# Local attention ahead of a fused layer: four PSUM banks for the first pair's squares, text statistics moved behind the first units, three banks and a VectorE sum at the end

**Profiler page.** One profiled execution on the slowest core, in us unless ns is written; L12 is line 12 of the kernel. 1 busy time (PEld: TensorE's weight loads), 2 busy tenths in 40 slices (PEclk: granted clock), 3 DMA queues, 4 the chain that ended last, 5 costly groups with the idle time before them and its releaser, 6 DMA issues. The chain is left out here.

```text
span 1456.4 us, 54430 instructions
## 1 busy us (share of the span) xinstructions
PE 1340.8 (92%) x20655; PEld 1206.8 (83%) x20655; DVE 1120.5 (77%) x2500; ACT 1080.0 (74%) x5823; POOL 804.3 (55%) x767
## 2 busy tenths in 40 slices
PE   3799999999999999999998578998999999969998
PEld 3699999999999999999998477887999999955665
DVE  3889999999999899999899567654667777764554
ACT  6899999999999999999993165554667767745554
POOL 4488888888888888888885414311800010022221
PEclk9999999999999999999999799999999999988999
DMA  7422222222222222222400040041100000003343
GB/s 224 150 90 89 89 90 89 89 90 89 89 89 89 89 90 89 89 90 92 155 3 2 20 98 2 3 175 32 30 31 31 2 31 30 31 30 77 87 97 87
DMA packets 83958, 107.37 MB, mean 74 GB/s; under 512 B 70466, under 2 KB 73538, under 8 KB 74562
## 3 DMA queue, kind: packets, MB, share of 16 engines
q1 hardware_dynamic: 83426, 101.99, 22.8%
q10 hardware_dynamic: 288, 2.10, 0.4%
HBM read 87.30 MB, written 18.87 MB: 73 GB/s over the span
## 5 line engine op out<-in xcount | busy, mean ns | idle before, releaser
L424 ACT ACTIVATE x_bank<-x_bank 128x64 f32<-128x64 f32 x2048 | 422.4, 266 | 41.1 <-PE x_bank L508 41.0
L424 ACT ACTIVATION_READ_ACCUMULATOR x_bank<-x_bank 128x1 f32 x2048 | 400.8, 217 | 0.0
L552 PE MATMUL v_bank<-w_v,pixel 128*128 128x128 f32 x2048 | 295.4, 288 | 9.0 <-DVE wv L703 5.1
L364 POOL TENSOR_TENSOR wv<-wv 128x1024 f32<-128x1024 f32 (+2 forms) x192 | 280.4, 1460 | 37.9 <-DVE wv L703 27.8
L545 PE MATMUL k_bank<-w_k,pixel 128*128 128x128 f32 x2048 | 280.3, 285 | 4.8 <-DVE kq L655 4.7
L552 PEld LDWEIGHTS v_bank<-w_v,pixel 128*128 128x128 f32 x2048 | 263.0, 198 | 18.1 <-DVE wv L703 15.6
L545 PEld LDWEIGHTS k_bank<-w_k,pixel 128*128 128x128 f32 x2048 | 257.5, 197 | 10.4 <-DVE kq L655 5.7
L414 ACT ACTIVATE pixel<-x_half 128x256 f32<-128x256 f32 x512 | 204.3, 527 | 5.8 <-DMA x_half<-in_x 5.8
L350 POOL TENSOR_TENSOR f<-pixel 128x1024 f32<-128x1024 f32 x64 | 151.3, 2364 | 97.8 <-ACT pixel L414 97.7
L703 DVE TENSOR_TENSOR wv<-v_bank,weight 128x512 f32<-128x512 f32 x256 | 173.3, 677 | 36.5 <-PE v_bank L552 31.2
L508 PE MATMUL x_bank<-centre,pixel 64*64 64x64 f32 x8192 | 157.2, 227 | 26.2 <-ACT x_bank L424 16.6
(11 more groups left out here) (195 smaller groups left out, 2458.5 us busy)
## 6 DMA issues: line engine op xcount, KB each, us to landing
x_half<-in_x SPq DMA_DIRECT2D x62, 1024.0 KB, 5.4
tokens_buffer<-h_scratch SPq DMA_DIRECT2D x1, 6144.0 KB, 18.3
h_scratch<-tokens_buffer SPq DMA_DIRECT2D x6, 1024.0 KB, 3.9
res<-h_scratch SPq DMA_DIRECT2D x32, 192.0 KB, 2.7
out<-final SPq DMA_DIRECT2D x32, 192.0 KB, 2.3
h_scratch<-tokens_buffer SPq DMA_DIRECT2D x2, 2048.0 KB, 15.9
x_half<-in_x ACTq DMA_DIRECT2D x2, 1024.0 KB, 6.6
h_scratch<-in_txt SPq DMA_DIRECT2D x1, 2048.0 KB, 11.1
```

The lines of the kernel that those rows point to most:

```text
L364: pool.tensor_tensor(s[:, 0:m], s[:, 0:m], s[:, m:2 * m], ALU.add).then_inc(agg_part, 1)
L424: last = act.activation(x_bank[img][:, n], x_bank[img][:, n], ACT.Square, accum_out=squares[slot % 2][:, group, img:img + 1])
L552: last = pe.matmul(v_bank[:, j, :], patches(slot, half, i, j), k.w_v[:], start=True, stop=True)
```

**Timings so far.**

| what | value |
|---|---|
| time, median of 3 runs | 1462.08 us (1459.28 to 1464.05) |
| time of the profiled execution | 1458.42 us |
| its span in the profile | 1456.4 us |
| mean granted clock of TensorE | 0.983 of full |
| busy over the span: TensorE, VectorE, ScalarE, GpSimd | 92%, 77%, 74%, 55% |

**Reference program.**

```python
x = features.reshape(b, c, h, s, w, s)                      # b 64, c 64, h = w = 16, s 4
reduce_feats = x.mean((3, 5)).reshape(b, c, hw).transpose(0, 2, 1)
unf = x.transpose(0, 1, 2, 4, 3, 5).reshape(b, c, hw, n).transpose(0, 2, 3, 1)   # n = 16 pixels a patch
q = _ln(reduce_feats, ln_q_w, ln_q_b) @ Wq.T                # one query a patch, 8 heads of 8
kv = _ln(unf, ln_kv_w, ln_kv_b) @ Wkv.T                     # a key and a value a pixel
attn = softmax(einsum('bhpd,bhpnd->bhpn', q * scale, k))
aggre = einsum('bhpn,bhpnd->bhpd', attn, v)                 # back to (b, hw, c)
h = reduce_feats + aggre @ proj_w.T + proj_b
...
h = concatenate([h, txt], axis=1)
h = h + tied_attention(_layernorm(h))
h = h + routed_feed_forward(_layernorm(h))
```

**Change tried.**

- Head, squares: for pair 0 the second quarter of each half is centred into the two `k_bank` banks, the first into `x_bank`; the weights are turned through `v_bank` and `a_bank` in place of `k_bank`. ScalarE squares all of pair 0 and takes its patch means before it reorders pair 1.
- Head, weights: only the key, value and query weights are turned before unit 0; the other six are turned between units 0 and 1, on TensorE and VectorE.
- Text: the 32 measurements are made in three batches (10, 11, 11) behind units 1, 2 and 3, the roots behind unit 4. Each text row is normalised on ScalarE later: none in units up to 5, two a unit in units 6 to 17, one a unit in units 18 to 57 (before: one a unit from unit 2 on).
- Tail: the values of units 62 and 63 go round three banks, `v_bank` and the two `x_bank`. The last unit's weighted values are added up by one VectorE reduction of 16 x 128 elements a row, and normalised by VectorE, in place of GpSimd's four additions and product; they come before the addition of unit 62's projected output (`finish`).

```diff
-        setup = SetupWeights(x, w, k, t, wv, [b[:].rearrange("p n c -> p (n c)") for b in k_bank])
+        setup = SetupWeights(x, w, k, t, wv, [v_bank[:].rearrange("p n c -> p (n c)"), a_bank])
+        def square_banks(r, half, part):
+            if r == 0 and part == 1:
+                return [b[:].rearrange("p n c -> p (n c)").rearrange("p (n c) -> p n c", c=64) for b in k_bank]
+            return x_bank
+        def squares_before(r, half, part):
+            done = 4 * r + 2 * half + part
+            return done - 1 if r == 0 else done
+        LATE = 2 * PAIRS - 2
+        def value_bank(u, i):
+            banks = [v_bank] + [b[:].rearrange("p n c -> p (n c)").rearrange("p (n c) -> p n c", c=P) for b in x_bank]
+            return banks[(4 * (u - LATE) + i) % 3] if u >= LATE else v_bank
+        def texts_normed(u):
+            return min(max(u - 5, 0), 12) * 2 + min(max(u - 17, 0), 40)
...
 # gpsimd
                         if unit_in(u - 2):
-                            sum_pixels(u - 2, half)
-                            normalise(u - 2, half)
+                            if u - 2 < 2 * PAIRS - 1:
+                                sum_pixels(u - 2, half)
+                                normalise(u - 2, half)
...
 # scalar
-                        if pair_in(r - 1):
-                            normalise_text(r - 1, half)
+                        for b in range(texts_normed(u - 1), texts_normed(u)):
+                            normalise_text(b)
...
-                over_pairs(body)
+                body(-2, -2 % RING)
+                for part in range(2):
+                    square_pixels(0, 0, 1, 1, part)
+                    square_pixels(0, 0, 1, 0, part)
+                patch_means(0, 0)
+                for i in range(4):
+                    reorder(1, 1, 0, i)
+                square_pixels(1, 1, 0, 1, 0)
+                affine_means(0)
+                square_pixels(1, 1, 0, 0, 0)
+                move_queries(0, 0)
+                reorder(1, 1, 1, 0)
+                reorder(1, 1, 1, 1)
+                square_pixels(1, 1, 0, 1, 1)
+                square_pixels(1, 1, 0, 0, 1)
+                reorder(1, 1, 1, 2)
+                reorder(1, 1, 1, 3)
+                over_pairs(body, 0)
...
 # tensor
-                        wait(pe, summed_squares[img], 4 * r + 2 * half + part)
+                        wait(pe, summed_squares[img], squares_before(r, half, part))
...
-                    wait(pe, wv_done, 4 * u + i)
+                    if u < LATE or 4 * (u - LATE) + i < 3:
+                        wait(pe, wv_done, min(4 * u + i, 4 * LATE))
+                        if u >= LATE and i > 0:
+                            pe.wait_ge(summed_squares[i - 1], 4 * PAIRS)
+                    else:
+                        pe.wait_ge(wv_done, 4 * u + i - 2)
+                    bank = value_bank(u, i)
...
-                setup.turn(pe)
+                setup.turn_first(pe)
+                turn_pixels(1, 1, 0, 0)
+                prepare_b(0)
+                pe.wait_ge(setup.weights_moved, 2)
+                queries(0)
+                turn_pixels(1, 1, 0, 1)
+                body(0, 0, (0,))
+                setup.turn_rest(pe)
                 pe.wait_ge(setup.weights_moved, 8)
-                body(-1, -1 % RING, (1,))
-                over_pairs(body, 0)
+                body(0, 0, (1,))
+                over_pairs(body, 1)
...
 # vector
+                def last_sum(u, half):
+                    dve.wait_ge(wv_done, 4 * u + 4)
+                    dve.wait_ge(agg_n_ready, u)
+                    dve.tensor_reduce(agg[:], wv[half][:].rearrange("p n c -> p c n"), AX, ALU.add).then_inc(agg_ready, 1)
+                    dve.wait_ge(agg_ready, u + 1)
+                    dve.wait_ge(inv_ready, u + 1)
+                    dve.wait_ge(agg_turned, u)
+                    dve.tensor_tensor(agg_n[:].rearrange("p (g d) -> p g d", d=8), agg[:].rearrange("p (g d) -> p g d", d=8),
+                                      spread(inv[half][:], 2, 8), ALU.mult).then_inc(agg_n_ready, 1)
...
+                        if u == 2 * PAIRS:
+                            weigh(u - 1, other, 3)
+                            last_sum(u - 1, other)
                         if unit_in(u - 2):
                             finish(u - 2, r - 1, half)
...
                 setup.prepare(dve)
+                body(-1, -1 % RING)
+                setup.move_first(dve)
+                body(0, 0, (0,))
+                setup.move_rest(dve)
+                body(0, 0, (1,))
                 dve.wait_ge(text_loaded, 16)
-                for r in range(12):
+                for r in range(10):
                     measure_text(r)
-                body(-2, -2 % RING)
-                body(-1, -1 % RING)
-                for r in range(12, PAIRS):
+                body(1, 1, (0,))
+                for r in range(10, 21):
                     measure_text(r)
+                body(1, 1, (1,))
+                for r in range(21, PAIRS):
+                    measure_text(r)
+                body(2, 2, (0,))
                 text_roots()
-                over_pairs(body, 0)
+                body(2, 2, (1,))
+                over_pairs(body, 3)
```

More of the change, by code:

```diff
@@ L105, in __init__ @@
         self.loaded, self.zeroed, self.made = t.sem("loaded"), t.sem("zeroed"), t.sem("made")
+        self.steps, self.turned = 0, 0
         self.vec, self.product, self.weights_moved = t.sem("vec"), t.sem("product"), t.sem("weights_moved")
@@ L142, in constants, with stepper, step @@
         pool.tensor_copy(self.k.ident16[:], self.k.ident[:]).then_inc(self.made, 1)
+    def stepper(self, dve):
+        def step(instruction):
+            self.steps += 1
+            instruction.then_inc(self.vec, 1)
+            dve.wait_ge(self.vec, self.steps)
+        return step
     def prepare(self, dve):
         C = 64
[L146 to L151, removed]
+        step = self.stepper(dve)
         dve.wait_ge(self.made, 2)
@@ L182, in prepare, with halves, move_first @@
         step(dve.tensor_tensor(self.brs[:], self.brs[:], self.bss[:], ALU.add))
[L184 to L192, removed]
+    def halves(self, dve, n, dst, src_of, scale=1.0):
+        dve.wait_ge(self.product, n + 1)
+        dve.tensor_scalar(dst[0:64, 0:64], src_of(0), scale, None, ALU.mult)
+        dve.tensor_scalar(dst[64:128, 64:128], src_of(1), scale, None, ALU.mult).then_inc(self.weights_moved, 1)
+    def move_first(self, dve):
+        C = 64
         dve.wait_ge(self.product, 1)
@@ L197, in prepare, with move_rest, copy @@
         last.then_inc(self.weights_moved, 1)
-        halves(1, self.k.w_q, lambda i: self.bank[1][64 * i:64 * i + 64, 0:64], C ** -0.5 * ROOT_FACTOR)
-        halves(2, self.k.w_proj, lambda i: self.bank[0][64 * i:64 * i + 64, 0:64], ROOT_FACTOR)
+        self.halves(dve, 1, self.k.w_q, lambda i: self.bank[1][64 * i:64 * i + 64, 0:64], C ** -0.5 * ROOT_FACTOR)
+    def move_rest(self, dve):
+        step = self.stepper(dve)
+        def copy(n, dst, src, scale=1.0):
+            dve.wait_ge(self.product, n + 1)
+            dve.tensor_scalar(dst, src, scale, None, ALU.mult).then_inc(self.weights_moved, 1)
+        self.halves(dve, 2, self.k.w_proj, lambda i: self.bank[0][64 * i:64 * i + 64, 0:64], ROOT_FACTOR)
         dve.wait_ge(self.product, 4)
@@ L213, in prepare, with next_bank, turn_first, turn_rest @@
         copy(7, self.k.expert_bias[:], self.bank[1][:, 0:32])
-    def turn(self, pe):
+    def next_bank(self, pe):
+        if self.turned >= 2:
+            pe.wait_ge(self.weights_moved, self.turned - 1)
+        self.turned += 1
+        return self.bank[(self.turned - 1) % 2]
+    def turn_first(self, pe):
         pe.wait_ge(self.made, 2)
         pe.wait_ge(self.vec, self.STEPS)
[L218 to L227, removed]
+        pe.transpose(self.next_bank(pe)[:, 0:128], self.wkv2[:].rearrange("p a b -> p (a b)"), self.k.ident[:]).then_inc(self.product, 1)
+        pe.transpose(self.next_bank(pe)[:, 0:64], self.wq2[:].rearrange("p a b -> p (a b)"),
+                     self.k.ident[0:64, 0:64]).then_inc(self.product, 1)
+    def turn_rest(self, pe):
+        for _ in range(2):
+            pe.transpose(self.next_bank(pe)[:, 0:64], self.proj2[:].rearrange("p a b -> p (a b)"),
                          self.k.ident[0:64, 0:64]).then_inc(self.product, 1)
-        b = start()
+        b = self.next_bank(pe)
         pe.wait_ge(self.weights_moved, 4)
         pe.matmul(b[:, 0:64], self.vbias_cols[:], self.projT[:], start=True, stop=True).then_inc(self.product, 1)
-        pe.transpose(start()[:, 0:128], self.wi[:].rearrange("p a b -> p (a b)"), self.k.ident[:]).then_inc(self.product, 1)
-        pe.transpose(start()[:, 0:64], self.wo_nat[:], self.k.ident[0:64, 0:64]).then_inc(self.product, 1)
-        pe.transpose(start()[:, 0:32], self.brs[:], self.k.ident[0:32, 0:32]).then_inc(self.product, 1)
```

(61 more changed lines are left out.)

**Forecast.** TensorE, busy 39.20 of 40 us, was to keep its steady rate, the change acting on head and tail. Tail 6 plus head 3.5 minus ScalarE's rows 1 gave about 8.5 us: 1453.5 us, range 1446 to 1459.5.

**Effect.** The kernel needs nearly the same time, 0.21% more.

The changed kernel took 1465.42 us (median of 20 runs) against 1462.32 us (20 runs): ratio 1.0021, with a 95% interval of 1.0012 to 1.0030. It is slightly slower, where about 8.5 us less were forecast. Its profiled execution took 1461.84 us with a span of 1459.7 us, 3.3 us over the span before.

The account below looks back on a forecast made before the run.

Parts of the forecast that it names:

- The tail gains 5.5 to 6 us: End of local attention: earlier last value quarter and VectorE's last sum together bring the next stage 5.5 to 6 us sooner.
- The three value banks: Tail: the last value quarter starts near 819.5 us instead of 822.35, a gain of about 3 us.
- The VectorE sum in place of GpSimd's: Tail, last unit: a 2.4 us reduction, product and addition, about 3.0 us, replace 5.5 us, a gain of 2.5 us.
- The root of pair 1 comes 7 to 8 us sooner: Head: the root of pair 1 starts near 51 to 52 us instead of 59.13, 7 to 8 us sooner.
- VectorE's slack of 1.2 us a unit: Units 1 to 5: of 10.4 us of text work on VectorE, only 4 to 5 us stretch the units.
- Two text rows a unit on ScalarE cost 1 us: Units 6 to 17: two text rows fill ScalarE's slack of 0.7 us a unit, charged at 1 us.
- a way to the other side: Units 2 to 5 and twelve later units: text eats head and tail, about 1461 us; within 0.3% 0.19, slower 0.05.
- The rival cause, TensorE's granted clock: Head: the new head's loss is TensorE's lower granted clock; a rival named with the experiments, without a chance.

**Why the prediction was wrong.**

The forecast was 8.5 us faster; the kernel became 3.1 us slower by the medians, and 3.5 us slower by the trace at the end of the local attention.

**Main cause: the text statistics on VectorE, put between the first units, lengthened them by 9.0 of their 11 us.** With that work left out (the text rows then stay unnormalised) and the rest of the change kept, the local attention ended 8.8 us sooner and the kernel took 1455.5 instead of 1465.4 us, 0.9942 of the kernel before. With the same work put ahead of the first product, it ended 6.9 us sooner and took 1457.9 us, 0.9963 of the kernel before. So the change without this one move is a gain.

The prediction's steps:

1. *The tail gains 5.5 to 6 us.* Right in kind, too large: with the tail's part alone the local attention ended 4.1 us sooner, and the kernel took 0.9961 of its time before. The three value banks gave 3.2 us, as forecast (3). The VectorE sum in place of GpSimd's gave 1.0 instead of 2.5, because its reduction took 3.58 us and not 2.4. I had scaled the 1.22 us of a reduction of 1024 elements, which reads its addends side by side (1.19 ns an element). The new one reads them 512 bytes apart, and it took 1.75 ns an element. The Trainium skill (SBUF — State Buffer, Door 1: The DMA port swizzle) says that an access pays when it leaves a 16-byte line; the measured 3.58 us agree in direction, and no run here varied the stride alone.
2. *The root of pair 1 comes 7 to 8 us sooner, and the head gains as much before the text is charged.* Too large by 4.4 us: the root came 5.7 us sooner (53.42 instead of 59.13 us), and even without any text on VectorE only 3.1 us of lead were left at unit 6. Most of the loss lies in the step from unit 1 to unit 2, 14.73 us without the text against 11.54 before. TensorE's first 16 key matmuls of unit 1 took 3.79 us there, at a granted clock of 0.50 (1.2 GHz) from 51 to 57 us; with the text work ahead of the first product they took 2.15 us at 1.00 (2.4 GHz), and the step 12.16 us. So some 2.5 us of the step go together with the clock. That the clock is their cause is not shown, since no run changed it alone.
3. *VectorE's slack of 1.2 us a unit swallows more than half of the 10.4 us of text, and 4 to 5 us stretch the units.* This is the step that failed. I read VectorE's idle time (35.93 busy in 40 us) as room. In this kernel it is a wait inside a loop: TensorE may write the next key quarter only when VectorE's product has freed the bank, and VectorE may weigh only when TensorE's values are there. Work put ahead of the product moves the whole loop: TensorE stood for 1.72, 1.31 and 4.13 us behind two of the batches and the roots (8.0 us in four waits from 60 to 120 us; one of 0.8 us in the kernel before, none without the text), and its busy time from 80 to 120 us was 32.17 us where it had been 38.65, while VectorE stayed at 37 of 40. Of 11 us (6.5 of measurements, 4.6 of roots) 2 were swallowed, not 6.
4. *Two text rows a unit on ScalarE cost 1 us.* Too small: the steps into six odd units grew from 12.09 to 12.58 us, 2.9 us in all. The rows stand ahead of the patch means for which VectorE's root waits (0.62 us instead of 0.31). With the extra rows moved to the last six units the long steps went back to 12.1 us, but three steps there grew by 0.5 to 1.0 us, and the kernel gained nothing (1466.1 us); with them in even units alone the steps into twelve odd units grew by 0.16 us each instead, and it gained nothing either (1465.6 us).

By the starts of VectorE's first product of each unit and of the next stage, the ledger against the kernel before is: 12.0 us ahead at unit 0, 6.3 lost in unit 0, 11.7 lost in units 1 to 5 (9.0 of them text), 2.9 lost in units 6 to 17, 1.2 won back up to unit 63, 4.3 won in the tail: 3.5 us behind. Against the forecast that is about 4.5 us for the text, 4.4 for the head, 1.9 for ScalarE's rows and 1.7 for the tail; the sum had also taken the upper ends of its terms (6 of 5.5 to 6, and 3.5 for a head of 2 to 4).

The forecast had named a way to the other side: nearly all text work stretches the units, and ScalarE's second row costs half a microsecond in each of twelve units. Its first half is what happened; of the second, half a microsecond in six units. At the forecast's own prices these terms add up to nearly 3 us slower (10.4 and 6 against 7.5 of head and 6 of tail), near 1465 us and not the 1461 it gave. That this sum meets the measured 1465.4 us is partly luck, as the rows cost 2.9 us and not 6, and head and tail gave 3.1 and 4.3. I gave it too little chance because I took the busy share for a measure of room.

The rival cause, TensorE's granted clock, is set aside for the text's 9.0 us: without the text statistics the clock from 40 to 80 us was 0.91, the same as in the changed kernel, and units 2 to 5 ran at 11.9 to 12.0 us. It was low before unit 2, so it stays open for the step from unit 1 to unit 2.

**What to carry to other kernels.**

Idle time of an engine inside a loop of handshakes is not room: ask which wait the inserted work stands in front of, and whether that wait's end is what another engine needs next. Here one-off work was cheapest where the engine waited for something outside the loop: put ahead of the first product, about 10 us of text work ended the local attention only 1.9 us later than no text work did. A head start at the first instruction of a pipeline is worth only what the slowest chain behind it keeps: here 12.0 us at unit 0 were 5.7 at unit 1 and 3.1 at unit 6 even without the text.

**What the runs showed of the hardware.**

The next stage, with the same code, took 173.3 us from its first projection matmul to the end of its last matmul in the profiled executions of the kernel before (839.46 to 1012.79) and after, and 177.1 to 177.5 us in those of the six experiments. The difference goes with the granted clock some 10 to 20 us into the stage; windows of the kernel before and of the kernel with the tail's part alone:

```profile
843.00:853.00 10.00, 6.83 (x117) 6.52 (x118) 5.51 (x14) 6.95 (x15) 0.00 (x0) 1.00 0.97 218
```

```profile
839.00:849.00 10.00, 7.09 (x78) 6.92 (x79) 3.52 (x6) 5.38 (x10) 0.00 (x0) 0.73 0.97 219
```

At 0.73 (part of the window at 1.2 GHz instead of 2.4) TensorE did 78 matmuls in place of 117, and VectorE and ScalarE did less too (3.52 and 5.38 us busy against 5.51 and 6.95), with the transfers as busy as before. The Trainium skill (TensorE: Matmul & The Clock Gate, What's actually happening) says that how many matmuls run slowly at the start of a kernel differs from run to run of one kernel. The traces show something like it at the start of a stage; no two of them are of the same kernel, but the 20 times of the kernel before alone lie between 1459.3 and 1464.4 us. Such a difference of 4 us is as large as the change's own effect, so single profiles of two kernels must be compared stage by stage.
